# One attention order for TensorE from three queues, with the outputs taken by ScalarE and divided in the last stage

## The diff under test

The order is made once for all 16 groups. Three queues (scores with the turns of the outputs among them, values, maxima with the turns of the maxima) are merged by a simulation that takes, at each step, the head that can start first; at a tie a maximum comes first if VectorE is about to run dry, then a score if ScalarE is, then a value. The values have no fixed places any more, and the maxima of a group can run as far ahead as their rows are loaded. The outputs of a group are turned into a score bank, at fixed places in the queue of scores (before score 13 of the next group and score 40 of the same group), and ScalarE takes them undivided, the sums to a tile of their own. The last stage begins with one reciprocal of all sums on VectorE, and GpSimd multiplies each tile of outputs by them, where ScalarE used to copy the tile. Two constants are also made in another order, and a semaphore increment ahead of each diagonal maximum is gone.

```diff
+            def divide(s, t, T, p):
+                at_least(pool, xt_ready, T - 1)
+                nc.gpsimd.tensor_tensor(xn[p][:].rearrange("p (h d) -> p h d", d=HD), g.vo[:, t, :].rearrange("p (h d) -> p h d", d=HD),
+                                        g.sums[:, t, :].unsqueeze(2).broadcast_to((P, HEADS, HD)), ALU.mult).then_inc(xn_ready, 1)
...
+                near = neighbour(kinds, s, t, 3)
+                if near is not None and not normed[near[0]]:
+                    divide(near[0], near[1], T + 3, 1 - p)
...
+                pool.wait_ge(inverted, 1)
+                for T in range(3):
+                    divide(0, T, T, T % 2)
...
+                nc.vector.reciprocal(g.sums[:], g.sums[:]).then_inc(inverted, 1)
...
+        COPY_O = {1: 8, 0: 36}
+        TURN_O = {1: 13, 0: 40}
...
+        def score_plan(G):
             plan = []
+            for n in range(NK):
+                if n == TURN_O[1] and not is_first(G):
+                    plan.append(("o", G - 1, 1))
+                if n == TURN_O[0]:
+                    plan.append(("o", G, 0))
+                plan.append(("score", G, n))
+            return plan + [("o", G, 1)] * is_last(G)
+        SCORES = [what for G in range(GROUPS) for what in score_plan(G)]
+        SLOT = {what: n for n, what in enumerate(SCORES)}
+        O_COUNT = {what: n for n, what in enumerate(w for w in SCORES if w[0] == "o")}
+        VALUES = [("value", G, j, half) for G in range(GROUPS) for j in range(QT) for half in range(j // (QT // 2), 2)]
+        RING = [("max", G, u) for G in range(GROUPS) for u in UNITS]
+        for G in reversed(range(GROUPS)):
+            RING.insert(min((G + 1) * NU + TURN_LATE, len(RING)), ("turn", G))
+        TURNED = {what[1]: n for n, what in enumerate(RING) if what[0] == "turn"}
...
+        HOP, ACT_COL, ACT_FIXED, DVE_COL, DVE_FIXED, O_COPY, O_TAKE = 160, 0.81, 115, 1.042, 125, 560, 650
+        ROWS_NS, MAX_NS, NEG_NS, HUNGRY = 18000, 3000, 900, 500
...
+        def weave():
...
+            s = v = r = acted = 0
+            while s < len(SCORES) or v < len(VALUES) or r < len(RING):
...
+                s_at = v_at = r_at = never
+                if s < len(SCORES):
+                    what = SCORES[s]
+                    s_at = 0.0 if s < NBANK else taken.get(s - NBANK, never) + HOP
+                    if what == SCORES[-1]:
+                        s_at = value_done.get((what[1], QT - 1, 1), never) + O_COPY + 2 * HOP
+                    elif what[0] == "o":
+                        s_at = max(s_at, copied.get(what[1:], never) + HOP)
+                    elif what[2] == 0:
+                        s_at = max(s_at, max_at.get(what[1], never))
+                if v < len(VALUES):
+                    G, j, half = VALUES[v][1:]
+                    v_at = max(exp_done.get((G, n), never) for n, u in enumerate(KEYED) if u[0] == j and u[2] == half) + HOP
+                    if j == 0 and G:
+                        v_at = max(v_at, copied.get((G - 1, half), never) + HOP)
+                if r < len(RING):
+                    what = RING[r]
+                    r_at = ring_free[r % NBANK] + HOP
+                    if what[0] == "turn":
+                        r_at = max(r_at, neg_at[what[1]] + HOP)
+                    elif what[2] == UNITS[0]:
+                        r_at = max(r_at, rows_at[what[1]])
+                wanted = [(max(clock, r_at), 0 if vector < clock + HUNGRY else 3), (max(clock, s_at), 1 if scalar < clock + HUNGRY else 4),
+                          (max(clock, v_at), 2)]
+                pick = min(range(3), key=lambda i: wanted[i])
+                what = ((RING, r), (SCORES, s), (VALUES, v))[pick]
+                what = what[0][what[1]]
+                clock = wanted[pick][0] + pe_ns(what)
...
+        WOVEN = weave()
...
+            for what in WOVEN:
+                if what[0] == "max":
+                    max_unit(*what[1:])
+                elif what[0] == "turn":
+                    turn_max(what[2], what[1] + 1)
+                elif what[0] == "score":
+                    if what == SCORES[0]:
+                        pe.wait_ge(pool_ready, 3 * NBUF)
+                    score(*what[1:])
+                elif what[0] == "value":
+                    value(*what[1:])
+                else:
+                    turn_o(*what[1:])
...
+            def take_o(G, half):
+                n = SLOT["o", G, half] % NBANK
+                t = (G // 8) * QT + half * (QT // 2)
+                h = (G % 8) * GH
+                o = scores[n][:].rearrange("p (i h d) -> p i h d", h=GH, d=32)
+                act.wait_ge(o_turned, G * 2 + half + 1)
+                nc.scalar.copy(g.sums[:, t:t + QT // 2, h:h + GH], o[:, :, :, HD])
+                dst = g.vo[:, t:t + QT // 2, h * HD:(h + GH) * HD]
+                nc.scalar.copy(dst.rearrange("p t (h d) -> p t h d", h=GH), o[:, :, :, 0:HD]).then_inc(o_taken, 1)
+            def turn(G):
+                for what in score_plan(G):
+                    if what[0] == "o":
+                        if is_last(G) and what[1:] == (G, 1):
+                            copy_o(G, 1)
+                        take_o(*what[1:])
+                    else:
+                        n = what[2]
+                        j, h, half = KEYED[n]
+                        for late, at in COPY_O.items():
+                            if n == at and G >= late:
+                                copy_o(G - late, late)
...
-            def outputs(base, n, bank, half, G1):
-
-                dve.wait_ge(ring_ready, base + n + 1)
-                o = bank[:].rearrange("p (i h d) -> p i h d", h=GH, d=32)
-                inv = inv_sum[:, half, :].rearrange("p (i h) -> p i h", h=GH)
-                own.then_wait(dve, nc.vector.reciprocal(inv, o[:, :, :, HD]))
-                dst = g.vo[:, bass.ds((G1 // 8) * QT + half * (QT // 2), QT // 2), bass.ds((G1 % 8) * (GH * HD), GH * HD)]
-                nc.vector.tensor_tensor(dst.rearrange("p t (h d) -> p t h d", h=GH), o[:, :, :, 0:HD],
-                                        inv.unsqueeze(3).broadcast_to((P, QT // 2, GH, HD)), ALU.mult).then_inc(ring_done, 1)
```

More of the change, by code:

```diff
@@ L2 @@
+import itertools
 from contextlib import ExitStack
@@ L426, in normalise @@
                 if not normed[s]:
-                    nc.scalar.copy(xn[p][:], g.vo[:, t, :]).then_inc(xn_ready, 1)
                     return
+                if s and isinstance(t, int) and t == 0 and not normed[s - 1]:
+                    act.wait_ge(xn_ready, T)
                 act.wait_ge(rstd_ready, T + normed_before(s) + 1)
@@ L954, in keys @@
             return min((i + 1) * P - half * D, D)
[L956 to L967, removed]
-            plan = []
[L969 to L998, removed]
-                a, z = queries(j, half)
[L1000 to L1017, removed]
-                    else:
[L1019 to L1034, removed]
-                    else:
[L1036 to L1039, removed]
@@ new lines, in bank_free, with pe_ns @@
+        def bank_free(eng, what):
+            if SLOT[what] >= NBANK:
+                before = SCORES[SLOT[what] - NBANK]
+                if before[0] == "o":
+                    eng.wait_ge(o_taken, O_COUNT[before] + 1)
+                else:
+                    eng.wait_ge(exped, before[1] * NK + before[2] + 1)
+        HOP, ACT_COL, ACT_FIXED, DVE_COL, DVE_FIXED, O_COPY, O_TAKE = 160, 0.81, 115, 1.042, 125, 560, 650
+        ROWS_NS, MAX_NS, NEG_NS, HUNGRY = 18000, 3000, 900, 500
+        def pe_ns(what):
+            if what[0] == "max":
+                return max(keys(what[2][1], what[2][2]) / 2.4 + 6, 62)
+            if what[0] == "score":
+                j, h, half = KEYED[what[2]]
+                a, z = queries(j, half)
+                return max((z - a) / 2.4 + 6, 62) + 75 * (a == j * P)
+            if what[0] == "value":
+                a, z = queries(what[2], what[3])
+                return (z - a) * 1.68 + 140
+            return 440 if what[0] == "o" else 60
@@ new lines, in weave @@
+        def weave():
+            never = float("inf")
+            out = []
+            clock = scalar = vector = 0.0
+            taken, value_done, exp_done, copied, pe_done = {}, {}, {}, {}, {}
+            ring_free = [0.0] * NBANK
+            rows_at = {G: 0.0 if G < 3 else never for G in range(GROUPS)}
+            max_at = {}
+            neg_at = {}
+            s = v = r = acted = 0
+            while s < len(SCORES) or v < len(VALUES) or r < len(RING):
+                while acted < s:
+                    what = SCORES[acted]
+                    if what[0] == "o":
+                        scalar = max(scalar, pe_done[what] + HOP) + O_TAKE
+                    else:
+                        G, n = what[1:]
+                        j, h, half = KEYED[n]
+                        for late, at in COPY_O.items():
+                            if n == at and G >= late and (G - late, late) not in copied:
```

(210 more changed lines are left out.)

42 lines of the change are left out of this document (20 added, 22 removed).

## What the kernel has to compute

```python
q, k, v = (x @ w for w in (wq, wk, wv))          # x: layer-normed, [2, 1024, 512]
q, k = rotary(q), rotary(k)                      # 32 heads of 16
scores = einsum('bqhd,bkhd->bhqk', q, k) / sqrt(16)
scores = where(causal, scores, finfo.min)
probs = softmax(scores, axis=-1)
x = x + einsum('bhqk,bkhd->bqhd', probs, v).reshape(b, s, d) @ wo
x = x + 0.5 * (layernorm(x) @ (wscale * sign(weight) + wbias).T)
```

## Baseline

| | before |
|---|---|
| time, median of 3 (lowest to highest) | 1143.91 us (1142.79 to 1144.31) |
| the profiled execution: time, span | 1142.62 us, 1140.8 us |
| TensorE busy | 1042.8 us (91%) |
| VectorE busy | 777.6 us (68%) |
| ScalarE busy | 568.7 us (50%) |
| GpSimd busy | 282.2 us (25%) |
| exponentials, L1207 | 768, 327.9 us |
| maxima, L1263 and L1267 | 512 and 256, 247.7 and 175.9 us |
| values, L1150 | 1,536 matmuls, 160.4 us |

### Its profile

The page is one execution under the profiler, slowest core; times in us unless marked ns, Lnnn a source line. Parts: engine busy times, 40 slices in busy tenths (PEclk is TensorE's granted clock), DMA queues, the critical chain, the costliest instruction groups (busy, mean ns, idle before and its releaser), DMA issues. The chain is left out here.

```text
span 1140.8 us, 20896 instructions
## 1 busy us (share of the span) xinstructions
PE 1042.8 (91%) x6366; PEld 646.1 (57%) x6366; DVE 777.6 (68%) x2303; ACT 568.7 (50%) x1186; POOL 282.2 (25%) x514
## 2 busy tenths in 40 slices
PE   1799999999979999437999999999999999999998
PEld 1688788887858878312334444444443444437887
DVE  2667666776456666357888888888888888703464
ACT  1444445443313333202456767677666776783342
POOL 1244678443135666460000000000000000000131
PEclk7699999999989999756989999999999999999999
DMA  8500000000013333395224443333333444000012
GB/s 261 189 1 0 1 0 1 0 1 1 0 37 84 84 83 96 97 136 68 32 27 57 57 58 57 57 49 47 44 48 45 58 57 57 3 1 1 1 55 93
DMA packets 46019, 58.27 MB, mean 51 GB/s; under 512 B 12136, under 2 KB 24808, under 8 KB 45936
## 3 DMA queue, kind: packets, MB, share of 16 engines
q1 hardware_dynamic: 39360, 55.27, 24.6%
q10 hardware_dynamic: 6576, 1.99, 1.2%
HBM read 40.07 MB, written 16.78 MB: 50 GB/s over the span
## 5 line engine op out<-in xcount | busy, mean ns | idle before, releaser
L1207 ACT ACTIVATE att_probs<-att_scores 128x512 f32<-128x512 f32 (+3 forms) x768 | 327.9, 496 | 169.6 <-PE att_scores L1139 156.4
L1263 DVE CUSTOM_DVE_ANT_0 att_ring<-att_ring,att_behind 128x128 f32<-128x128 f32 (+3 forms) x512 | 247.7, 502 | 55.9 <-PE att_ring L1111 38.3
L1111 PE MATMUL att_ring<-att_k_rows,att_q_rows 96*128 96x512 bf16 (+3 forms) x768 | 232.5, 346 | 39.8 <-DMA att_k_rows<-k_parts 31.8
L1135 PE MATMUL att_scores<-att_q_rows,att_k_rows 99*128 99x512 bf16 (+3 forms) x768 | 225.3, 332 | 8.2 <-DMA att_q_rows<-att_neg_turned 3.7
L1267 DVE TENSOR_REDUCE att_part_max<-att_ring 128x1 f32<-128x512 f32 x256 | 175.9, 687 | 7.4 <-PE att_ring L1111 5.5
L1111 PEld LDWEIGHTS att_ring<-att_k_rows,att_q_rows 96*128 96x128 bf16 x768 | 66.1, 98 | 197.7 <-DVE att_part_max L1263 81.9
L1150 PE MATMUL att_o<-att_probs,att_v_rows 128*32 128x512 f32 (+3 forms) x1536 | 160.4, 497 | 0.0
L1232 POOL COPY att_v_rows<-v_then_o 128x512 f32<-128x512 f32 x16 | 9.9, 616 | 455.9 <-PE att_o L1150 455.9
L1135 PEld LDWEIGHTS att_scores<-att_q_rows,att_k_rows 99*128 99x128 bf16 x768 | 73.7, 98 | 77.3 <-ACT att_probs L1207 44.3
L1139 PE MATMUL att_scores<-att_ident_b,att_causal 128*128 128x128 bf16 x512 | 108.0, 220 | 0.0
L375 PE MATMUL ffn_y_bank<-w_hi,ffn_xt_lo 128*128 128x512 f32 x192 | 82.7, 430 | 1.6 <-DVE x L562 1.6
(11 more groups left out here) (170 smaller groups left out, 1855.8 us busy)
## 6 DMA issues: line engine op xcount, KB each, us to landing
att_q_rows<-q_parts SPq DMA_DIRECT2D x96, 128.0 KB, 4.5
att_k_rows<-k_parts SPq DMA_DIRECT2D x90, 128.0 KB, 7.6
q_parts<-qkv_parts SPq DMA_DIRECT2D x48, 128.0 KB, 2.3
k_parts<-qkv_parts SPq DMA_DIRECT2D x48, 128.0 KB, 2.3
x<-in_L_attn_data SPq DMA_DIRECT2D x4, 1024.0 KB, 11.5
out<-x SPq DMA_DIRECT2D x16, 256.0 KB, 2.0
v_then_o<-in_L_ffn_W_base SPq DMA_DIRECT2D x1, 1024.0 KB, 6.6
mask_in<-in_L_attn_mask SPq DMA_DIRECT2D x1, 1024.0 KB, 9.5
```

The source lines that it names most:

```text
L1111: nc.tensor.matmul(bank[:, 0:w], q_rows[buf][0:ROWS, h, i * P:(i + 1) * P], k_rows[buf][0:ROWS, h, half * D:half * D + w], start=True, sto ...
L1135: last = nc.tensor.matmul(bank[:, 0:z - a], k_rows[buf][0:ROWS + 3, h, j * P:(j + 1) * P], q_rows[buf][0:ROWS + 3, h, a:z], start=True, st ...
L1207: nc.scalar.activation(probs[j % 2][:, h, a:z], scores[n % NBANK][:, 0:z - a], ACT.Exp, scale=float(HD) ** -0.5).then_inc(exped, 1)
L1263: nc.vector.tensor_tensor_reduce(out=bank[:, 0:w], in0=bank[:, 0:w], in1=behind[:, D - w:D], scale=1.0, scalar=NEG, op0=ALU.add, op1=ALU.m ...
```

## On the chip

The kernel now needs 1.2% more time.

| | before | changed |
|---|---|---|
| time, median of 4 (lowest to highest) | 1144.11 us (1142.79 to 1145.47) | 1157.97 us (1157.35 to 1160.57) |
| profiled execution: time, span | 1142.62, 1140.8 us | 1160.57, 1158.8 us |
| TensorE busy | 1042.8 us | 1043.7 us |
| VectorE busy | 777.6 us | 762.8 us |
| ScalarE busy | 568.7 us | 571.7 us |

The ratio of the times is 1.0125 (95% interval 1.0105 to 1.0145): slower by 14 us. The work of TensorE is what it was.

The account below looks back on a forecast made before the run. It took TensorE, through how densely its matmuls follow one another in the attention, to bound the kernel: 1143.9 - 19.5 (steady groups) - 4.5 (first and last group) + 2 (last stage) = 1122 us, between 1103 and 1141 us.

Parts of the forecast that it names:

- TensorE sets the pace: Attention, steady stretch: TensorE busy 98.84 of 100 us at full clock, VectorE 87.54, ScalarE 69.42; matmul density counts.
- One order over all groups lets TensorE take whichever of three queues is ready: Attention, also over group borders: claimed to win 1.3 us in each of 15 groups, 19.5 us.
- its strongest way to the other side: TensorE's fixed order assumes wrong readiness: each group waits 1 us more, time 1161 us; slower by over 0.2% had chance 0.10.
- its sum: Forecast total: 1143.9 - 19.5 - 4.5 + 2 = 1122 us, the 2 being the last stage's loss.
- The gain of 1.3 us a group: Steady attention groups: the part of 3.2 us of TensorE waiting to be won in each of 15 groups, 19.5 us.
- 3.2 us a group left over: Attention group of 30.79 us less 27.6 us of priced work: TensorE waits for a bank or exponential, or changes over.
- The 4.5 us to be won at the first and last group: First and last attention groups, where one queue used to run alone: an estimated gain of 4.5 us.
- The 2 us to be lost at the start of the last stage: Last stage starts behind a reciprocal, with its first two tiles from GpSimd: about 2 us lost.
- the 1.29 us it was priced by: GpSimd's tiles at the last stage's start, priced by its nearest profile row, 1.286 us an operation.

## Review

### Why the prediction was wrong

The main cause of the 14 us is one wait. The new order places the first-half values of a key tile where the seventh exponential of that tile, the last that they need, is done, but the program makes TensorE wait there for the eighth. TensorE executes its list in order, so it stood still at four places of each group, although work behind them was ready: 1.55 us a group against the order's plan. At one such place the seventh exponential ended at 740.02 us and freed the bank of the next score, the eighth ended at 740.59, and the values started at 740.64. With the wait made exact and the order untouched, the period fell from 32.04 to 30.58 us and the kernel took 1136.07 us instead of 1157.97. That is 22 us, more than the whole loss of 14. With the wait left and the order told of it, it took 1144.57 us.

Point by point:

- That TensorE sets the pace, and that the density of its matmuls decides, held. Its clock was granted in full in both steady stretches (1.00) and its matmuls were the same in number in the whole kernel (6,366); what changed is that it is busy 95.83 of 100 us instead of 98.84, and 99.15 with the exact wait.
- "One order over all groups lets TensorE take whichever of three queues is ready", worth 1.3 us a group, is the step that failed: each group lost 1.25 us instead. Nothing is taken at run time: the list is fixed when the program is built, and it is as good as its account of each wait. The Trainium skill says of the engine (PSUM — Partial Sum Buffer, section "Engine vs sequencer instructions"): matmuls start and complete in program order. By that, one wait that is stricter than the order assumes holds up everything behind it, and the trace agrees: values at 740.64 us behind a maximum at 739.93, and 0.15 us behind it with the exact wait. The prediction named a wrong readiness as its strongest way to the other side, at 1 us a group and 1161 us, and gave 0.10 to a slower kernel; it came at 1.25 us a group and 1158 us. It looked for it at an output turn or a maximum ahead of a score, and not at the values, and that the two times lie so close is partly luck: the first two groups gained 11.7 us and the last two groups and the last stage lost 14.5, of which its sum had 2. The cause could be read in the two kernels before any run: the old order took the values for ready after `exp_done[keyed_until(what[1]) - 1]`, as the program still waits, and the new one replaced that by `u[2] == half` and left the program's `keyed_until(j)` alone.
- The gain of 1.3 us a group, 19.5 us in all, was too much even for the order as meant: with the exact wait the period is 30.58 us, 0.21 us under the 30.79 of before. The prediction had 3.2 us a group left over for waits and changes of work together, and gave no size to either. The changes of work alone are a third of it: with the exact wait values start 0.15 us after a 128-column maximum (729.84 and 729.99 us), where the next matmul otherwise starts 0.06 us after one of 128 columns (802.08 and 802.14 us in the kernel before). There are twelve blocks of values a group, each later by 0.09 to 0.10 us, so some 1.1 us go at the change to values, and the kernel before loses the same 0.10 us at each such change.
- The 4.5 us to be won at the first and last group had the wrong shape. The first two groups gained 11.7 us (76.1 to 64.4 us): the old plan had 72 blocks of maxima to make beside the scores of group 0, the new one 47. But the maxima are then less far ahead at the end, and the last two groups became longer, by 7.8 us in the changed kernel and 4.5 us with the exact wait; group 14 has 38 blocks of maxima beside it instead of 24. That these belong together is read from the traces and not tested: before, the last maxima were transferred 10 us ahead of group 15's first score (994.1 and 1004.1 us), and after the change 2 us ahead of it (1008.8 and 1011.0 us). With the exact wait the profiled execution is 7.3 us shorter than before, and more than all of that comes from the first two groups (14.3 us); the twelve steady groups give 3.2.
- The 2 us to be lost at the start of the last stage were a third of it; the stage took 6.7 us more. Its first transpose came 4.9 us after the last outputs instead of 1.0, and from there it took 2.7 us longer. The reciprocal was left unsized. All sums at once, 512 columns, took VectorE 3.35 us, and GpSimd's first product waited for it. With only the first 128 columns inverted at the start (0.95 us) TensorE's first transpose waited 3.00 us instead of 5.40 and the kernel took 1154.61 us, 3.4 us less. GpSimd's product took 1.06 us; the 1.29 us it was priced by are those of an addition.
- The other suspect, ScalarE's new work, is cleared: with the copy of the outputs left out, 0.76 us a group, the kernel took 1157.87 us.

What stays open: how much the order could still win, since the exact wait and the split reciprocal were not run together, and why group 15, which has no maxima beside it before or after, takes 2.7 us longer than before even with the exact wait. The outputs that ScalarE copies there don't explain it by themselves: without these copies, with the strict wait in place, the group took 31.5 us, and 31.4 with them.

### What to carry to other kernels

An order made when the program is built is a second copy of the program's waits: derive both from one expression, or compare each wait with the readiness that the order assumes, because a wait that is stricter by one item stops an in-order engine with ready work behind it. Planned starts set beside the starts of the trace, kind by kind, show the place (1.55 us at four blocks of values) where averages of busy time show only 3 points. And an operation that is moved out of sixteen turns into one place must be priced there in its new size, because what was hidden beside other work now stands alone in front of a stage.

### What was not expected of the hardware

The reciprocal costs VectorE far more per column than its maxima: 3,353 ns for 512 columns, 2,543 for 384 and 952 for 128, so (3,353 - 952) / 384 = 6.3 ns a column. The masked maximum (L1323) of the changed kernel takes 705 ns for 512 columns and 307 for 128, 1.0 ns a column. The Trainium skill (VectorE: DVE Perf Modes, section "First, the fixed hardware budget") says that the reciprocal is an iterative divide with a repeat count of 8; it gives no time for it. That the iteration makes the column six times as dear would fit, but no run here shows it. In the kernel before, 16 columns at a time cost 254 ns. That lies on the same line (952 - 112 x 6.25 = 252), but most of it doesn't depend on the columns, so the price of a column couldn't be seen there.

The idle time ahead of the last stage was also paid in clock. The windows of the kernel before, then of the changed kernel:

```profile
1029.00:1032.00 3.00, 1.20 (x8) 0.73 (x8) 1.36 (x4) 1.22 (x3) 0.18 (x3) 1.00 0.03 5
1032.00:1035.00 3.00, 2.43 (x13) 1.96 (x13) 1.32 (x2) 2.62 (x5) 0.00 (x0) 0.59 0.00 0
1035.00:1042.00 7.00, 7.00 (x35) 5.71 (x34) 1.35 (x3) 1.38 (x3) 0.00 (x0) 0.93 0.00 0
```

```profile
1040.00:1047.00 7.00, 1.08 (x12) 0.57 (x12) 3.35 (x1) 1.13 (x4) 0.94 (x4) 0.77 0.00 0
1047.00:1054.00 7.00, 6.18 (x20) 4.83 (x21) 1.38 (x2) 1.17 (x2) 4.43 (x5) 0.50 0.01 2
1054.00:1062.00 8.00, 8.00 (x43) 6.55 (x41) 2.58 (x4) 1.41 (x3) 2.13 (x2) 1.00 0.00 0
```

After TensorE had been idle for 5.40 us, the granted clock of the 7 us from 1047 was 0.50, the lower level of 1.2 GHz, and its products of 512 columns started 0.43 us apart (1051.69 to 1052.12) until it came back; at full clock they start 0.23 us apart (1054.63 and 1054.86). Before, where TensorE was idle for 1.72 us there, the clock fell as well, but for a shorter time: 0.59 in the 3 us from 1032 and 0.93 in the next 7. No run separates what the clock alone cost.
